# A graph network on one core: zero matmuls in the lead-in, and a node's own linear part moved into the node stage

## The diff under test

The preparation stage projects a block to the 160 columns of `table0` only. It keeps the transposed rows of a chunk together and stores them as `turned0`, in one DMA for each chunk; `own0` is gone. The node stage loads a block's transposed rows, and TensorE adds their product with the own weights to the sums in PSUM, by two more matmuls a block. The edge weights of a pair come from two matmuls of 64 rows each, one for each tile, instead of one of 128 rows with a block-diagonal matrix; their PSUM tile has one buffer of two banks instead of two buffers of one bank. TensorE's sequencer loads a group's offsets two steps before the group instead of at its start. Ahead of the first groups (steps 0 to 55), one or three matmuls of zeros into an unused PSUM bank are put before the wait for the eviction. Cut to its core:

```diff
@@ build: tensors
-        table0=dram("table0", [N, C]), own0=dram("own0", [N, PRE]),
+        table0=dram("table0", [N, C]), turned0=dram("turned0", [N // TB, 96, 2, TB]),
-                    acc=ps(layer, "acc", [128, 4, 4, GWIN]), w=ps(layer, "w_ps", [128, 2, 2, 256]),
+                    acc=ps(layer, "acc", [128, 4, 4, GWIN]), w=ps(layer, "w_ps", [128, 2, 512]),
-                    x=sb(layer, "x_mid", [TB, 2, C]), own=sb(layer, "own", [TB, 2, PRE]),
+                    x=sb(layer, "x_mid", [TB, 2, C]), h0_t=sb(layer, "h0_t", [96, 2, 2, TB]),
@@ prepare_stage
-        h_t = sb_in(ctx, "h_t", [96, 3, 2, TB])
-        rows_out = sb_in(ctx, "rows_out", [TB, 3, CB, ROW])
+        h_t = sb_in(ctx, "h_t", [96, 3, CB, 2, TB])
+        rows_out = sb_in(ctx, "rows_out", [TB, 3, CB, C])
...
                     for part in PARTS:
-                        sp.dma_start(chunk_of(table_dram, k)[part], rows_out[part, k % 3, :, 96:96 + C]) \
-                            .then_inc(stored[k % 3], 16)
-                        sp.dma_start(chunk_of(own_dram, k)[part, :, 0:96], rows_out[part, k % 3, :, 0:96]) \
-                            .then_inc(stored[k % 3], 16)
-                        sp.dma_start(chunk_of(own_dram, k)[part, :, 96:PRE], rows_out[part, k % 3, :, 96 + C:ROW]) \
-                            .then_inc(stored[k % 3], 16)
+                        sp.dma_start(chunk_of(table_dram, k)[part], rows_out[part, k % 3, :, :]).then_inc(stored[k % 3], 16)
+                    sp.dma_start(d["turned0"][CB * k:CB * k + CB, :, :, :].rearrange("b p k n -> p b (k n)"),
+                                 h_t[:, k % 3, :, :, :].rearrange("p b k n -> p b (k n)")).then_inc(stored[k % 3], 16)
...
-                        dve.tensor_scalar(rows_out[:, k % 3, blk, :], out[0:TB, j % 4, 0:ROW], node_w[:, j:j + 1], None,
+                        dve.tensor_scalar(rows_out[:, k % 3, blk, :], out[0:TB, j % 4, 0:C], node_w[:, j:j + 1], None,
                                           ALU.mult).then_inc(q["out"], 1)
...
-                        act.wait_ge(q["mm"], j - 2 if j >= 2 else 0)
-                        act.activation(h_t[:, j % 3, :, :], turned[0:96, j % 4, 0:2 * TB]
+                        if blk == 0 and k >= 3:
+                            act.wait_ge(stored[k % 3], 48 * (k // 3))
+                        act.activation(h_t[:, k % 3, blk, :, :], turned[0:96, j % 4, 0:2 * TB]
...
-                    pe.matmul(out[0:TB, j % 4, 0:160], h_t[0:S, j % 3, 0, :], w_s[:, :], start=True, stop=True)
-                    pe.matmul(out[0:TB, j % 4, 160:ROW], h_t[:, j % 3, 1, :], w_v[:, :], start=True, stop=True) \
+                    pe.matmul(out[0:TB, j % 4, 0:S], h_t[0:S, k % 3, blk, 0, :], w_s[:, :], start=True, stop=True)
+                    pe.matmul(out[0:TB, j % 4, S:C], h_t[:, k % 3, blk, 1, :], w_v[:, :], start=True, stop=True) \
                         .then_inc(q["mm"], 1)
@@ fused_pass: VectorE
-                dve.scalar_tensor_tensor(pre[:, :], mid[0:TB, 0:PRE], b["node_w"][:, blk:blk + 1], own[:, par, :],
-                                         ALU.mult, ALU.add).then_inc(s["pre"], 1)
+                dve.tensor_scalar(pre[:, :], mid[0:TB, 0:PRE], b["node_w"][:, blk:blk + 1], None, ALU.mult) \
+                    .then_inc(s["pre"], 1)
@@ fused_pass: TensorE
             def weights(pair):
                 body, p = divmod(pair, 5)
                 pe.wait_ge(s["hid_act"], 2 * body + (1 if p < 3 else 2))
-                if pair >= 2:
-                    pe.wait_ge(s["products"], 2 * (pair - 1))
-                pe.matmul(w[0:TE, pair % 2, :, 0:W5], hid[:, TE * p:TE * p + TE], b["fc2"][:, :, :],
-                          start=True, stop=True).then_inc(s["w_mm"], 1)
+                if pair >= 1:
+                    pe.wait_ge(s["products"], 2 * pair)
+                for t in range(2):
+                    mm = pe.matmul(w[0:TE, t, 0:W5], hid[S * t:S * t + S, TE * p:TE * p + TE],
+                                   b["fc2"][S * t:S * t + S, t, :], start=True, stop=True)
+                mm.then_inc(s["w_mm"], 1)
+
+            def offsets(g):
+                packed = pe.value_load(e["packed_off"][0:1, g:g + 1])
+                return [nc.s_assert_within(packed // 64 ** k % 64, 0, GWIN - WIN) for k in range(G)]
+
+            def fill_wait(n):
+                for _ in range(n):
+                    pe.matmul(turned_ps[:, :], e["zeros_b"][:, 0:128], e["zeros_b"][:, :], start=True, stop=True)
 
             def begin_group(g):
...
                 pe.wait_ge(s["onehots"], g + 1)
-                packed = pe.value_load(e["packed_off"][0:1, g:g + 1])
-                return [nc.s_assert_within(packed // 64 ** k % 64, 0, GWIN - WIN) for k in range(G)]
...
+                pe.wait_ge(s["loaded"][blk % 2], 32 * (blk // 2) + 32)
                 for k in range(2):
-                    mm = pe.transpose(mid[0:TB, 96 * k:96 * k + 96], agg_t[:, k, nodes(blk)], ident[0:96, 0:96])
+                    own, rows0 = (b["c_s"], S) if k == 0 else (b["c_v"], 96)
+                    pe.matmul(mid[0:TB, 96 * k:96 * k + 96], agg_t[:, k, nodes(blk)], ident[0:96, 0:96],
+                              start=True, stop=False)
+                    mm = pe.matmul(mid[0:TB, 96 * k:96 * k + 96], h0_t[0:rows0, blk % 2, k, :], own[:, :],
+                                   start=False, stop=True)
                 mm.then_inc(s["back"], 1)
...
             pe.wait_ge(s["ready"], 1)
+            off_next = offsets(0)
             for step in range(FIRST, LAST):
                 u = step - LAG
...
                 if 0 <= step < NG * G:
                     if step % G == 0:
-                        off = begin_group(step // G)
+                        if u + 2 < 0:
+                            fill_wait(1 if step % 2 == 0 else 3)
+                        begin_group(step // G)
+                        off = off_next
                     scatter(step, off[step % G])
+                    if step % G == G - 2 and step // G + 1 < NG:
+                        off_next = offsets(step // G + 1)
```

More of the change, by code:

```diff
@@ L156, in build @@
                     node_w=sb(layer, "node_w1", [TB, N // TB]), m_s=sb(layer, "m_s", [S, 224]),
-                    m_v=sb(layer, "m_v", [96, 480]), maps=sb(layer, "maps", [TB, 2, MAPS * C]),
+                    m_v=sb(layer, "m_v", [96, 480]), c_s=sb(layer, "c_s", [S, 96]), c_v=sb(layer, "c_v", [96, 96]), maps=sb(layer, "maps", [TB, 2, MAPS * C]),
                 )
@@ L215, in prepare_stage @@
     BLOCKS, K, PG, NG = N // TB, N // (TB * CB), T // BT, T // G
-    ROW, XB = C + PRE, 7
+    XB = 7
     zeros, R = e["zeros"], a["attr_t"].shape[1]
@@ L223, in prepare_stage @@
         h = sb_in(ctx, "h", [TB, 2, CB, C])
-        h_t = sb_in(ctx, "h_t", [96, 3, 2, TB])
-        rows_out = sb_in(ctx, "rows_out", [TB, 3, CB, ROW])
-        w_s, w_v = sb_in(ctx, "w_s0", [S, S + 96]), sb_in(ctx, "w_v0", [96, 192])
+        h_t = sb_in(ctx, "h_t", [96, 3, CB, 2, TB])
+        rows_out = sb_in(ctx, "rows_out", [TB, 3, CB, C])
+        w_s, w_v = sb_in(ctx, "w_s0", [S, S]), sb_in(ctx, "w_v0", [96, 96])
         node_w = sb_in(ctx, "node_w", [TB, N // TB])
@@ L245, in prepare_stage @@
         turned, out = ps_in(ctx, "turned", [128, 4, 512]), ps_in(ctx, "proj", [128, 4, 512])
-        x_dram, table_dram, own_dram = node_blocks(a["x"]), node_blocks(d["table0"]), node_blocks(d["own0"])
+        x_dram, table_dram = node_blocks(a["x"]), node_blocks(d["table0"])
         stored = [q["stored0"], q["stored1"], q["stored2"]]
@@ L281, in _ @@
                 sp.dma_start(b["m_v"][:, :], a["m_v"]).then_inc(q["layer"], 16)
+                sp.dma_start(b["c_s"][:, :], a["own_s"]).then_inc(q["layer"], 16)
+                sp.dma_start(b["c_v"][:, :], a["own_v"]).then_inc(q["layer"], 16)
                 for k in range(2):
@@ L313, in _ @@
                     for part in PARTS:
-                        sp.dma_start(chunk_of(table_dram, k)[part], rows_out[part, k % 3, :, 96:96 + C]) \
-                            .then_inc(stored[k % 3], 16)
-                        sp.dma_start(chunk_of(own_dram, k)[part, :, 0:96], rows_out[part, k % 3, :, 0:96]) \
-                            .then_inc(stored[k % 3], 16)
-                        sp.dma_start(chunk_of(own_dram, k)[part, :, 96:PRE], rows_out[part, k % 3, :, 96 + C:ROW]) \
-                            .then_inc(stored[k % 3], 16)
+                        sp.dma_start(chunk_of(table_dram, k)[part], rows_out[part, k % 3, :, :]).then_inc(stored[k % 3], 16)
+                    sp.dma_start(d["turned0"][CB * k:CB * k + CB, :, :, :].rearrange("b p k n -> p b (k n)"),
+                                 h_t[:, k % 3, :, :, :].rearrange("p b k n -> p b (k n)")).then_inc(stored[k % 3], 16)
                 for r in range(min(3, K)):
-                    sp.wait_ge(stored[r], 96 * ((K - 1 - r) // 3 + 1))
+                    sp.wait_ge(stored[r], 48 * ((K - 1 - r) // 3 + 1))
             @block.gpsimd
```

(25 more changed lines are left out.)

## The computation

```python
h = relu(layernorm(x))
s, v = h[:, :64], h[:, 64:].reshape(n, 32, 3)
sc_s = s @ sc_ws * a / sqrt(64)                    # a node's own linear part, "own"
sc_v = einsum('nci,cd->ndi', v, sc_wv) * a / sqrt(32)
h_s = s @ lin1_ws * a / sqrt(64)                   # what edges gather, "table"
h_v = einsum('nci,cd->ndi', v, lin1_wv) * a / sqrt(32)
w = silu(edge_scalars @ fc_w1 / 8) @ fc_w2 / 8     # 224 weights for each edge
mid = products of w, h_s[src], h_v[src], edge_attr
o = segment_sum(mid, dst) @ lin2 * a * const
pre = sc + o                                       # then gates, and x = x + gated
```

## The kernel as it stood

| | |
|---|---|
| median of 3 runs | 3846.34 us (3845.99 to 3855.2) |
| the profiled execution | 3852.2 us, span 3850.4 us |
| preparation stage, in the profile | about 0 to 146 us |
| update stage, in the profile | from about 2950 us |
| granted clock, 200 to 210 us, and 210 to 220 us | 1.00, and 0.63 |
| TensorE busy, whole span | 3109.3 us (81%) |
| VectorE busy | 2411.9 us (63%) |
| ScalarE busy | 1836.2 us (48%) |
| GpSimd busy | 2971.5 us (77%) |
| GpSimd gathers, 831 | 1021 ns each, 293.7 us of issue idle before them |
| GpSimd additions, 831 | 1640 ns each, 215.3 us of issue idle before them |
| VectorE's idle time before its first product of a pair | 990.2 us, of it 698.2 us for gathers |

### Its profile

The page is one execution under the profiler, slowest core; times in us unless marked ns, Lnnn a source line. Parts: engine busy times, 40 slices in busy tenths (PEclk is TensorE's granted clock), DMA queues, the critical chain, the costliest instruction groups (busy, mean ns, idle before and its releaser), DMA issues. The chain is left out here.

```text
span 3850.4 us, 69855 instructions
## 1 busy us (share of the span) xinstructions
PE 3109.3 (81%) x16216; PEld 2051.0 (53%) x16382; DVE 2411.9 (63%) x5801; ACT 1836.2 (48%) x6535; POOL 2971.5 (77%) x2003
## 2 busy tenths in 40 slices
PE   7778787777788878888777887777875888898987
PEld 4467666666666666666666666666652222222222
DVE  4347555555555555555555555555553888898887
ACT  4224433343334333334333333443333888888886
POOL 1237888888888888888888888888875888888887
PEclk9989888888888887788888888887856999999998
DMA  8426555555555555555555555555564111111010
GB/s 229 132 68 127 113 113 112 113 115 108 116 112 112 111 116 113 105 111 115 115 111 110 112 114 113 113 112 114 114 111 77 26 36 32 36 36 42 26 31 15
DMA packets 418707, 369.60 MB, mean 96 GB/s; under 512 B 84920, under 2 KB 373345, under 8 KB 418064
## 3 DMA queue, kind: packets, MB, share of 16 engines
q0 software_dynamic: 159552, 136.26, 24.4%
q1 hardware_dynamic: 255216, 216.53, 21.2%
q10 hardware_dynamic: 3552, 12.34, 0.8%
HBM read 238.50 MB, written 126.42 MB: 95 GB/s over the span
## 5 line engine op out<-in xcount | busy, mean ns | idle before, releaser
L765 POOL DMA_INDIRECT sums<-msg_late,idx_now x831 | 1363.1, 1640 | 267.9 <-issue 215.3
L753 POOL DMA_INDIRECT gathered<-table,src_i x831 | 848.5, 1021 | 403.2 <-issue 293.7
L1126 PEld LDWEIGHTS acc<-hot,msg 128*96 128x96 f32 (+1 forms) x6680 | 861.2, 202 | 493.5 <-issue 480.0
L1126 PE MATMUL acc<-hot,msg 128*96 128x64 f32 (+1 forms) x6680 | 867.4, 283 | 212.5 <-issue 146.5
L1022 ACT ACTIVATE msg_late<-msg_ps 128x160 f32<-128x160 f32 x831 | 249.9, 301 | 1319.3 <-PE msg_ps L1152 1234.7
L819 DVE TENSOR_TENSOR msg<-w_ps,gathered 128x256 f32<-128x256 f32 x418 | 177.2, 424 | 990.2 <-DMA gathered<-table,src_i 698.2
L1407 ACT ACTIVATE y_terms<-ym,sums_in 125x64 f32<-125x64 f32 x3200 | 682.7, 466 | 126.0 <-PE ym L1485 125.4
L1152 PE MATMUL msg_ps<-window,turned_sb 80*128 80x160 f32 x1662 | 489.9, 383 | 29.4 <-ACT turned_sb L1028 24.2
L1109 PE MATMUL w_ps<-fc,hid 128*128 128x448 f32 x836 | 495.8, 682 | 0.6 <-ACT hid L1006 0.6
L1145 PE MATMUL turned_ps<-same,hot_late 128*80 128x128 f32 x1662 | 379.4, 316 | 0.0
L1343 POOL TENSOR_TENSOR half<-terms 125x1024 f32<-125x1024 f32 x100 | 235.6, 2356 | 138.4 <-DVE terms L1548 131.2
(11 more groups left out here) (191 smaller groups left out, 4348.1 us busy)
## 6 DMA issues: line engine op xcount, KB each, us to landing
src_rows<-in_src SPq DMA_DIRECT2D x167, 320.0 KB
window<-maps SPq DMA_DIRECT2D x831, 50.0 KB
maps<-maps SPq DMA_DIRECT2D x50, 390.6 KB
es<-in_edge_t SPq DMA_DIRECT2D x84, 192.0 KB
gathered<-table,src_i POOLq DMA_INDIRECT x831, 2.6
sums<-msg_late,idx_now POOLq DMA_INDIRECT x831
sums<-zeros ACTq DMA_DIRECT2D x24, 500.0 KB, 4.4
es<-in_edge_t SPq DMA_DIRECT2D x84, 128.0 KB
```

Of the source, the lines that this page charges most:

```text
L753: pool.indirect_dma_start(gathered[:, n % BT, :], None, d["table0"][:, :], bass.IndirectOffsetOnAxis(ap=e["src_i"][:, n:n + 1], axis=0)) \
L765: pool.indirect_dma_start(d["sums1"][t % TABLES][:, :], bass.IndirectOffsetOnAxis(ap=e["idx_now"][:, g % 3, k:k + 1], axis=0), msg_late[:, ...
L1126: mm = pe.matmul(acc[0:m, c, :, ds(off, WIN)], msg[:, n % MSGS, col:col + m], hot[:, g % 2, k, 1:5, :], start=False, stop=(k == G - 1), sk ...
```

## Expected

GpSimd's indirect DMAs were taken to bound the steady stage, so only an earlier start pays: 3846 less 17 us (preparation) and 27 us (lead-in, about 2.3 us in twelve groups) is 3802, stated as 3804 us, range 3780 to 3828 us.

## Timing with the edit

Faster: a run takes 1.2% less time than it did.

The changed kernel takes 3801.19 us, a median of 4 runs (3798.25 to 3808.94), beside 3846.16 us of the kernel before on the same chip (3843.08 to 3855.2): a ratio of 0.9882, 95% interval 0.986 to 0.9905. That is a gain of 1.2%, or 45.0 us, and the interval excludes 1. The profiled execution has a span of 3797.2 us; the one of before has 3850.4 us; these two lie 53.2 us apart, 8 us more than the medians.

What follows compares the result with a forecast made beforehand.

Steps and rivals of the forecast that it cites:

- GpSimd sets the pace of the steady stage, so nothing is won there: Steady edge stage: GpSimd's 610 indirect DMAs and 0.3 us issue idles fill nearly all 1000 us; TensorE's saving is worth nothing.
- a single weight buffer costs nothing there: Steady edge stage: one weight buffer should cost nothing, because VectorE already waits for gathers.
- The forecast's way to a slower kernel: Steady stage: tight TensorE-VectorE alternation makes GpSimd wait 0.25 us per pair, +104 us, ending near 3906 us; slower 0.04.
- Preparation, 17 us: Preparation, 0 to 146 us: about 1.5 us in each of ten chunks plus 2 us from fewer stores, -17 us.
- 0.8 us less was expected for a block's two projections: Preparation: projection falls from 352 to 160 columns; of about 1.75 us a block, 0.8 us is saved as weight loads remain.
- the expected 0.3: Preparation: the 582 ns eviction of a block becomes 0.3 us shorter.
- 2 us were expected from fewer stores at the end: End of preparation: fewer stores save 2 us.
- the 15 us expected: Preparation: about 1.5 us gained in each of ten chunks, since ScalarE's work and normalization wait stay serial.
- Early offsets, 1.2 us a group, 14 us in all: Lead-in: loading offsets early saves about 1.2 us a group, over twelve groups.
- Halved weight matmuls, a gain of about half a microsecond a group: Lead-in: two half-height matmuls save about 0.45 us a pair, 1.1 us a group; the wait for products takes half back.
- Zero matmuls, 0.6 us a group: Lead-in: zero matmuls fit in the pause; a clock that holds more often gives perhaps 0.6 us a group.

Runs made afterwards that it cites:

- the run that reached 4021.88 us: The changed kernel with the offset load back at the start of each group, zero matmuls and split weights kept: 4021.88 us, ratio 1.0441.
- the own part: Only the changes to preparation, stores and node stage, against the kernel before; weights, offsets and zero matmuls as before: 3837.22 us, ratio 0.9975.

## Afterwards

### Why the total was predicted right and its terms were not

**The measured outcome and its cause.** The kernel went from 3846.16 to 3801.19 us. The largest part, 28.8 us in the profiles, is a shorter lead-in: 125.0 us from GpSimd's first gather to its first addition instead of 153.8. Its main cause is that TensorE's sequencer loads a group's offsets (where in the sums each tile is added) two steps ahead instead of at the group's start. Two pairs of runs differ in that alone, all with the new preparation and one weight matmul a pair. Without zero matmuls, the early load took the lead-in from 155.9 to 122.6 us and the kernel from 3837.22 to 3795.07 us. With them, it took the lead-in from 152.0 to 122.5 us and the kernel from 3824.61 to 3795.96 us. The rest of the gain is the smaller preparation, which alone gave 3837.22 us against 3848.0 us. These two parts give the whole gain; the others in the change add nothing to it.

**GpSimd sets the pace of the steady stage, so nothing is won there: right, with a condition that was missed.** Of 1000 to 2000 us before, GpSimd was busy 814.3 us, and 161.3 us of its idle time were put down to issue, 0.3 us at a time. From first to last addition before took 2635.9 us and after 2630.8 us. But the prediction also said that a single weight buffer costs nothing there. Beside the halved weight matmuls that holds only because the offsets are early: the changed kernel with late offsets needed 2812.4 us for the same stretch, and with one weight matmul and two buffers late offsets cost nothing there (2629.8 us). The margin had become thin, as TensorE is busy 88.8% of 1000 to 2000 us instead of 80.8%, at a clock of 0.74 instead of 0.82. The forecast's way to a slower kernel was that TensorE and VectorE alternate tightly at the single buffer until GpSimd waits. GpSimd did come to wait in the run that reached 4021.88 us, but not by that way: none of TensorE's idle time over those 1000 us before a pair's weights was put down to VectorE, and TensorE was busy 907.96 us of 1000 at a clock of 0.68.

**Preparation, 17 us: right for the stage, too large for the kernel, off in its pieces.** The first gather starts at 126.5 us instead of 147.3, and between 126.2 and 131.7 us in all seven kernels with this preparation, so the stage ends 15.6 to 21.1 us earlier. But with this part alone the kernel gained only 10.8 us (4.6 to 14.2 us by the interval), and its profile has a lead-in that is 2.1 us longer. 0.8 us less was expected for a block's two projections. They took 1.75 us back to back and now 1.27 (starts at 116.14 and 117.41 us), 0.48 less; their weight loads still take 0.49 us each. The eviction's mean fell from 582 to 457 ns, 0.1 us instead of the expected 0.3. 2 us were expected from fewer stores at the end: the last eviction is 7.9 us ahead of the first gather before (139.35 to 147.25 us) and 7.7 us after (118.79 to 126.48), so 0.2 us. In their place the chunks gained more than the 15 us expected: that last eviction itself comes 20.6 us earlier.

**Early offsets, 1.2 us a group, 14 us in all: mechanism right, size half of the truth.** Put back beside one weight matmul and zero matmuls, the late load costs 29.5 us of lead-in (152.0 against 122.5). About half is the load itself, by an estimate of 12 groups at the 1.2 us of idle time that the traces show. The rest goes with the clock, which fell from 0.99 to 0.86 over 150 to 300 us. Before, the pause of 1.74 us for ScalarE's eviction and the 1.23 us of the load had only 0.4 us of zero matmuls (those that clear the sums) between them, and the clock was 0.86 too; with the pause alone (early load, one weight matmul, no zero matmuls in the pause) it was 0.99. The prediction saw that the two together cost clock, and credited the repair to the zero matmuls. The Trainium skill, page "TensorE: Matmul & The Clock Gate", section "HAM oscillation — how this bites in real kernels", describes waits for DMA between bursts of matmuls that put the array back to half its rate again and again. Here the waits are for an eviction and for a load of the sequencer, and the traces agree on the effect: the weights take 1.81 us at the lower level behind such a pause, and 1.02 us at the upper.

**Halved weight matmuls, a gain of about half a microsecond a group: the step that failed.** A pair's weights were made by two matmuls of 64 rows, one for each tile, instead of one of 128 rows. The halves do run side by side: the same 448 columns take 0.65 us a pair instead of 1.02 at the full clock, 0.37 us less where 0.45 was expected. The Trainium skill, the same page, section "Why this matters for your kernels", says that matmuls of few rows placed on different row groups run concurrently, and the trace agrees. Yet the lead-in was 125.0 us with them and 122.5 us with one matmul and two buffers, everything else alike. And the split took clock: without zero matmuls the lead-in ran at 0.56 with the halves and took 175.2 us, and at 0.99 with one matmul and took 122.6 us. Whether the height of the matmuls or the single buffer does that stays open; TensorE waited for the buffer 0.2 us in that whole lead-in.

**Zero matmuls, 0.6 us a group: wrong as a term of its own.** Beside one weight matmul they are worth 0.1 us of lead-in with early offsets (122.6 to 122.5) and 3.9 us with late ones (155.9 to 152.0; the medians of these two lie 12.6 us apart, most of it outside the lead-in, where no zero matmuls stand, and no cause is shown for that). Beside the halves they are worth 50.2 us (175.2 to 125.0), about what the halves cost without them. In this change they pay back a debt of another part, and one who removed them alone would credit them with all of the gain (3849.29 us without them).

That the terms met the measured total, 44 us predicted and 45.0 us measured, is luck. Added one at a time, in kernel time, the own part gave 10.8 us (its term was 17), the early load 42.2 us (14; the kernel before itself measured 2 us apart beside these two runs), the zero matmuls -0.9 us (7) and the halves with their single buffer -5.2 us (7), the last two within the spread of the runs. One term was too small by about as much as the other three were too large.

### What to carry to other kernels

Price the parts of a change that act on a clock together, not one by one: undo each part, and also each pair of parts, since one part may only repair what another broke. Before pauses are filled, remove what makes them; here, beside one weight matmul, a sequencer's load moved by two steps was worth 28.7 to 42.2 us, and the matmuls of zeros nothing that shows on top of it. A matmul made shorter on an engine that doesn't set the pace can be worth nothing and still use up the margin of the stage.

### What the runs showed of the hardware that was not expected

- The granted clock can stay at its lower level in a stretch where TensorE is busy nearly all the time: 0.50 in each 10 us from 150 to 250 us, with 8.09 to 10.00 us busy in each. With one 128-row matmul and two PSUM buffers in place of two 64-row ones and one buffer, all else alike, it was 0.99 over 150 to 300 us.
- The same exchange moves the steady clock from 0.74 to 0.85 over 1000 to 2000 us, with TensorE's busy time falling from 887.88 to 801.29 us although its weight matmuls are longer at the same clock. Whether the height of the matmuls or the single buffer is the cause stays open. TensorE waits 22.9 us for products before its weight matmuls over these 1000 us of the changed kernel, and only 0.2 us in the lead-in without zero matmuls, where the clock is 0.56.
